# Cross-attention block on eight cores: low parts written in place, high parts in six slots of dead space, every place list replaced

## What was changed

The low part of a half unit's weights is written over the weights themselves (`kv_l` lies over `raw_kv`). The high parts get six slots of half a unit over `enc_tok` and `w_qkv`, which are dead after the self-attention's values and the turned encoder rows are made. The same 24 fills (units 10 to 15) are split as before. The casts and the low parts no longer stand in fixed places (`SPLITS`, `LOWS`, and the block behind the cross-attention), but in lists of their own, and all other lists are replaced too. The fills stand 19 / 22 / 11 / 12 in the self, cross, wide and last stretch. Of the 12 casts, 3 stand in the cross-attention, 5 in the wide and 4 in the last part of the list; the encoder rows are split ahead of the first cast, between the two `context_norm` of the cross-attention. VectorE has a second `more()` in each wide step.

```diff
--- before.py
+++ after.py
@@ -36,7 +36,11 @@
 HEAD_RING, PT_RING = 8, 6
 EARLY_UNITS = 8
 SLOTS = 12
-SPLIT_FROM, RING_W = 10, 2
+RING_H = 6
+
+
+SPLIT = ((10, 0), (10, 1), (11, 0), (11, 1), (12, 0), (12, 1), (13, 0), (13, 1), (14, 0), (14, 1), (15, 0), (15, 1))
+LOW_DVE = ()
 LAG1, TAIL1 = 3, 5
 
 VEC = {}
@@ -57,23 +61,29 @@
 
 
 FILLS = {
-    "PE": [[2, 0, 1, 1, 0, 0, 0, 2, 0, 0, 1, 0, 1, 2, 1, 0, 0, 2, 2], [4, 0, 1, 1, 2, 0, 1, 2, 0, 0, 1, 0, 1, 2,
-        1, 4, 0, 1, 0, 0, 4], [1, 1, 1, 1, 1, 1, 1, 1, 1, 1, 1, 1, 0, 0, 0, 0, 0, 0, 0, 0, 0, 0, 4], [1, 1, 1,
-        1, 0, 0, 1, 1, 1, 1, 0, 0, 0, 0, 0, 0, 0, 0, 0, 0, 0, 0, 0]],
-    "ACT": [[0, 0, 1, 0, 0, 0, 0, 0, 1, 0, 0, 1, 0, 1, 0, 1, 1, 0, 1, 2], [0, 0, 1, 0, 0, 1, 0, 0, 1, 0, 0, 1, 0,
-        1, 0, 1, 0, 3, 0, 0, 2], [1, 0, 1, 0, 1, 0, 1, 0, 1, 0, 1, 0, 0, 0, 0, 0, 0, 0, 0, 0, 0, 0, 2], [1, 0,
-        1, 0, 0, 0, 1, 0, 1, 0, 0, 0, 0, 0, 0, 0, 0, 0, 0, 0, 0, 0, 0]],
-    "DVE": [[0, 0, 0, 0, 1, 0, 0, 0, 0, 0, 1, 0, 1, 1, 0, 1, 0, 1], [1, 1, 0, 0, 1, 0, 0, 1, 0, 0, 1, 0, 2, 1, 1,
-        1, 1, 1, 0], [2, 0, 0, 1, 0, 1, 0, 1, 0, 1, 0, 1, 0, 1, 0, 0, 0, 0, 0, 0, 0, 0, 0, 0], [1, 1, 0, 0, 1,
-        0, 1, 0, 0, 0, 1, 0, 1, 0, 0, 0, 0, 0, 0, 0, 0, 0, 0, 0, 0]],
-    "POOL": [[2, 0, 2], [5, 0, 1], [0, 2], [2, 0, 1], [0, 0, 0]]}
+    "PE": [[2, 0, 1, 2, 2, 1, 0, 3, 0, 0, 1, 0, 1, 1, 1, 1, 0, 2, 1], [4, 1, 1, 1, 1, 2, 0, 1, 0, 0, 1, 0, 0,
+        1, 1, 0, 4, 0, 1, 0, 3], [1, 1, 0, 0, 1, 1, 0, 0, 0, 0, 0, 0, 0, 0, 0, 0, 1, 1, 0, 0, 0, 1, 4], [1,
+        1, 0, 1, 1, 1, 0, 0, 0, 1, 0, 2, 1, 2, 0, 0, 0, 1, 0, 0, 0, 0, 0]],
+    "ACT": [[0, 1, 0, 1, 0, 1, 0, 1, 0, 0, 1, 1, 0, 0, 0, 1, 1, 0, 1, 0], [2, 0, 1, 0, 1, 0, 1, 0, 0, 0, 0, 1,
+        0, 0, 1, 0, 2, 0, 0, 0, 2], [2, 0, 0, 0, 0, 0, 0, 1, 0, 0, 0, 0, 0, 0, 0, 0, 0, 0, 1, 0, 0, 1, 1],
+        [0, 1, 0, 1, 0, 0, 1, 0, 0, 0, 0, 1, 0, 1, 0, 1, 0, 0, 0, 0, 0, 0, 0]],
+    "DVE": [[0, 0, 0, 0, 1, 0, 0, 0, 1, 0, 1, 1, 1, 1, 1, 0, 1, 0], [1, 1, 0, 1, 0, 1, 0, 0, 1, 0, 0, 0, 2, 0,
+        1, 1, 1, 1, 0], [1, 1, 0, 0, 0, 0, 0, 0, 0, 0, 0, 0, 0, 0, 0, 0, 0, 0, 0, 1, 0, 0, 0, 0, 0, 0, 0, 0,
+        0, 0, 0, 0, 0, 1, 0, 0, 0, 0, 0, 1, 0, 0, 0, 0, 0], [1, 0, 1, 0, 1, 0, 0, 0, 0, 0, 0, 0, 0, 0, 0, 0,
+        0, 0, 1, 0, 0, 1, 0, 0, 0, 0, 1, 0, 0, 0, 0, 0, 1, 0, 0, 1, 0, 0, 0, 0, 0, 0, 0, 0, 0, 0]],
+    "POOL": [[0, 2, 0, 0, 0, 0, 3, 0, 0, 1, 0, 0, 0, 0, 0, 0, 0, 0, 2], [0, 0, 0, 0, 0, 0, 0, 1, 1, 0, 0, 0, 0,
+        2, 0, 0, 0, 1, 0, 0, 0, 0, 0, 0, 0, 0], [0, 0, 0, 0, 1, 0, 0, 0, 0], [0, 0, 0, 0, 0, 0, 2, 0, 0]],
+    "DVE, high": [[0, 0, 0, 0, 0, 0, 0, 0, 0, 0, 0, 0, 0, 0, 0, 0, 0, 0], [0, 0, 0, 0, 0, 0, 0, 0, 0, 0, 0, 0, 0, 2,
+        0, 0, 0, 1, 0], [0, 1, 1, 0, 0, 0, 0, 0, 0, 0, 0, 0, 0, 0, 0, 0, 0, 1, 0, 0, 0, 0, 0, 0, 1, 0, 0, 0,
+        0, 0, 0, 0, 0, 0, 1, 0, 0, 0, 0, 0, 0, 0, 0, 0, 0], [0, 1, 0, 0, 0, 0, 0, 0, 0, 0, 0, 0, 0, 0, 0, 0,
+        0, 1, 0, 0, 0, 0, 0, 2, 0, 0, 0, 0, 0, 0, 0, 0, 0, 0, 0, 0, 0, 0, 0, 0, 0, 0, 0, 0, 0, 0]],
+    "POOL, low": [[0, 0, 0, 0, 0, 0, 0, 0, 0, 0, 0, 0, 0, 0, 0, 0, 0, 0, 0], [0, 1, 0, 0, 0, 0, 0, 0, 0, 0, 0, 1, 0,
+        0, 0, 1, 0, 0, 1, 0, 0, 2, 0, 1, 0, 0], [0, 0, 0, 0, 0, 0, 0, 1, 0], [1, 0, 0, 0, 0, 0, 1, 2, 0]],
+}
+POOL_PLACES = 8
 MLP_PARTS = 4
 RING_KV, RING_VB = 8, 4
 RING_Q, RING_O = 8, 7
-
-SPLITS = {2: (12, 0), 3: (12, 1), 6: (13, 0), 7: (13, 1), 10: (14, 0), 11: (14, 1), 16: (15, 0), 17: (15, 1)}
-
-LOWS = ((0, 0, 0), (0, 0, 2), (0, 0), (3, 0, 1), (0, 0, 0))
 
 
 def build(nc, x_in, enc_in, mask_self, mask_cross, consts, vec_in, row_in, w_qkv_in, w_ao_in, w_q_in, w_kv_in,
@@ -110,16 +120,26 @@
         encT = sb("encT", [P, KD, S])
         w_up, w_down = sb("w_up", [P, KD, FF]), sb("w_down", [P, NF, D])
 
+
+        stack.append(ExitStack())
         raw_kv = sb("raw_kv", [P, RING_KV, 4 * D])
+        stack.pop().close()
+        kv_l = sb("kv_l", [P, RING_KV, 4 * D], f32r)
         raw_vb = sb("raw_vb", [P, RING_VB, 2, 2 * HD1])
         v_bias = sb("v_bias", [P, RING_VB, 2 * HD1])
         keys = [sb("keys0", [P, EARLY_UNITS, 2, SP])]
         vals = [sb("vals0", [P, EARLY_UNITS, KT, 2 * HD1])]
 
 
+
+        encTh, encTl = sb("encTh", [P, KD, S], f32r), sb("encTl", [P, KD, S], f32r)
         stack.append(ExitStack())
-        enc_tok = sb("enc_tok", [P, KT, D])
-        w_qkv, w_ao = sb("w_qkv", [P, KD, 3 * D]), sb("w_ao", [P, KD, D])
+        enc_tok, w_qkv = sb("enc_tok", [P, KT, D]), sb("w_qkv", [P, KD, 3 * D])
+        stack.pop().close()
+        kv_h = sb("kv_h", [P, RING_H, 2 * D], f32r)
+
+        stack.append(ExitStack())
+        w_ao = sb("w_ao", [P, KD, D])
         w_q, w_kv, w_co = sb("w_q", [P, KD, D]), sb("w_kv", [P, KD, 2 * D]), sb("w_co", [P, KD, D])
         mask = [sb(f"mask{a}", [P, S]) for a in range(2)]
         pen = [sb(f"pen{a}", [P, S]) for a in range(2)]
@@ -151,9 +171,6 @@
         vals.append(sb("vals1", [P, SLOTS - EARLY_UNITS, KT, 2 * HD1]))
 
 
-        encTh, encTl = sb("encTh", [P, KD, S], f32r), sb("encTl", [P, KD, S], f32r)
-        kv_h, kv_l = sb("kv_h", [P, RING_W, 4 * D], f32r), sb("kv_l", [P, RING_W, 4 * D], f32r)
-
 
 
 
@@ -183,7 +200,7 @@
 
         m_up, m_gelu, m_down = sem("m_up"), sem("m_gelu"), sem("m_down")
 
-        enc_hi, enc_lo, kv_hi, kv_lo = (sem(n) for n in ("enc_hi", "enc_lo", "kv_hi", "kv_lo"))
+        enc_hi, enc_lo, kv_hi, kv_lo, kv_lo2 = (sem(n) for n in ("enc_hi", "enc_lo", "kv_hi", "kv_lo", "kv_lo2"))
         q_scaled, vb_diff, kb, f_mm, f_key, f_val = (sem(n) for n in (
             "q_scaled", "vb_diff", "kb", "f_mm", "f_key", "f_val"))
 
@@ -232,6 +249,14 @@
         def weights_of(u, c):
 
             return slice(c * 2 * D, (c + 1) * 2 * D)
+
+        def low_part(i):
+
+            u, c = SPLIT[i]
+            return (t[:, u % RING_KV, weights_of(u, c)] for t in (kv_l, raw_kv))
+
+        def lows_before(i, by_dve):
+            return sum((half in LOW_DVE) == by_dve for half in SPLIT[:i])
 
         def fill_bank(p):
             return bank[6 + p % 2]
@@ -347,22 +372,20 @@
         @block.gpsimd
         def _(pool):
             room, filled = places("POOL"), [0]
-            low_room, split = (n for part in LOWS for n in part), [SPLIT_FROM]
+            low_room = places("POOL, low")
+            lows = (i for i in range(len(SPLIT)) if SPLIT[i] not in LOW_DVE)
 
             def more():
                 for _ in range(next(low_room)):
-                    for c in range(2):
-                        split_lo(split[0], c)
-                    split[0] += 1
+                    split_lo(next(lows))
                 for _ in range(next(room)):
-                    value_bias(filled[0] + 1)
+                    value_bias(filled[0])
                     filled[0] += 1
 
-            def split_lo(u, c):
-                at = weights_of(u, c)
-                pool.wait_ge(kv_hi, 2 * (u - SPLIT_FROM) + c + 1)
-                pool.tensor_tensor(kv_l[:, u % RING_W, at], raw_kv[:, u % RING_KV, at], kv_h[:, u % RING_W, at],
-                                   ALU.subtract).then_inc(kv_lo, 1)
+            def split_lo(i):
+                pool.wait_ge(kv_hi, i + 1)
+                low, weights = low_part(i)
+                pool.tensor_tensor(low, weights, kv_h[:, i % RING_H, :], ALU.subtract).then_inc(kv_lo, 1)
 
             def layer_norm(c):
                 t = ln_tile(c)
@@ -397,27 +420,28 @@
             pool.wait_ge(init, 1)
             for c in range(KT):
                 layer_norm(c)
-            value_bias(0)
             for a, part in enumerate(PART):
-                more()
+                for _ in range(POOL_PLACES):
+                    more()
                 if a == 0:
                     add_bias(0)
+                    more()
                 layer_norm(a + 2)
-                more()
+                for _ in range(POOL_PLACES):
+                    more()
                 add_bias(a + 1)
                 more()
-
+                more()
             layer_norm(4)
-            more()
+            for _ in range(POOL_PLACES):
+                more()
             add_bias(3)
-            more()
-
             for ph, part in enumerate(WIDE):
-                more()
+                for _ in range(POOL_PLACES):
+                    more()
                 layer_norm(5 + ph)
                 more()
                 add_bias(4 + ph)
-                more()
 
 
         @block.scalar
@@ -602,8 +626,16 @@
         @block.vector
         def _(dve):
             room, filled = places("DVE"), [0]
+            high_room, high = places("DVE, high"), [0]
 
             def more():
+                for _ in range(next(high_room)):
+                    if high[0] == 0:
+                        encoder_high()
+                        encoder_low()
+                    split_hi(high[0])
+                    split_lo(high[0])
+                    high[0] += 1
                 for _ in range(next(room)):
                     unit_value(filled[0])
                     filled[0] += 1
```

(67 more changed lines are left out.)

## The computation

```python
# first layer
x = hidden_states + attention(q, k, v, ltor_mask) @ w_ao + b_ao
x = x + attention(q2, k2, v2, cross_mask) @ w_co + b_co
x = x + gelu(layernorm(x) @ w1 + b1) @ w2 + b2
# second layer, for i in (1, 2): B=4, D=256, H=16, K=128, F=1024
qh = (layer_norm(x) @ wq + bq).reshape(b, q_len, H, K)
kh = (kv_in @ wk + bk).reshape(b, t, H, K)      # plus one bias key
vh = (kv_in @ wv + bv).reshape(b, t, H, K)      # plus one bias value
logits = einsum('bqhk,bthk->bhqt', qh, kh) / sqrt(K)
x = x + einsum('bhqt,bthk->bqhk', softmax(logits), vh).reshape(...) @ wo + bo
# last MLP
x = x + gelu(layer_norm(x) @ w_fc1 + b_fc1) @ w_fc2 + b_fc2
```

## Where the time went without the edit

| what | value |
|---|---|
| median of 3 runs | 185.43 us (184.07 to 186.48) |
| profiled execution, its own time | 185.47 us |
| span of its slowest core (core 1) | 183.7 us, granted clock 1.000 |
| spans of the eight cores | 181.1 to 183.7 us |
| TensorE matmul busy | 173.6 us, 95% |
| VectorE, ScalarE, GpSimd busy | 53%, 53%, 21% |
| chain that ended last | TensorE 88%, VectorE 4%, no visible cause 3%, ScalarE 2%, GpSimd 1% |
| TensorE waits in the trace, all | 7.7 us in 12 waits |
| fills in the self / cross / wide / last stretch | 15 / 25 / 16 / 8 |

### One profiled run, no edit

One profiled execution on the slowest core, in us unless ns is written; L12 is line 12 of the kernel. 1 busy time (PEld: TensorE's weight loads), 2 busy tenths in 40 slices (PEclk: granted clock), 3 DMA queues, 4 the chain that ended last, 5 costly groups with the idle time before them and its releaser, 6 DMA issues.

```text
span 183.7 us, 3754 instructions; the slowest of 8 cores (181.1 to 183.7 us)
## 1 busy us (share of the span) xinstructions
PE 173.6 (95%) x1242; PEld 151.8 (83%) x1242; DVE 97.0 (53%) x303; ACT 96.6 (53%) x258; POOL 39.3 (21%) x58
## 2 busy tenths in 40 slices
PE   7899897999999999999999999999988999999894
PEld 7877685888787887987989999988977999988792
DVE  2349940243997225974695557633496454560400
ACT  3157984243689553533365465673345555676250
POOL 4203110061321003784050503501251000000300
PEclk9999999999999999999999999999999999999999
DMA  4899699887998306995000568849300069100000
GB/s 119 249 355 242 197 343 314 306 248 247 265 336 296 129 4 114 284 274 192 0 0 0 116 200 269 274 124 223 123 0 0 0 131 347 41 0 4 0 0 29
DMA packets 16194, 29.36 MB, mean 160 GB/s; under 512 B 1456, under 2 KB 7344, under 8 KB 16176
## 3 DMA queue, kind: packets, MB, share of 16 engines
q1 hardware_dynamic: 15888, 28.97, 52.3%
q10 hardware_dynamic: 288, 0.16, 0.3%
HBM read 29.00 MB, written 0.13 MB: 159 GB/s over the span
## 4 chain that ended last, share of the span: by engine, by line
PE 88%; DVE 4%; issue 3%; ACT 2%; POOL 1%; DVEq 0%; ACTq 0%; POOLq 0%
PE bank L892 13%; PE bank L889 13%; PE quad L1088 8%; PE quad L1101 8%; PE bank L1135 7%; PE bank L1123 7%; PE quad L1110 4%; PE quad L1065 4%; PE bank L1002 4%; PE bank L959 4%; PE bank L1073 4%; PE quad L944 2%; PE bank L974 2%; PE bank L920 2%; PE bank L908 1%
## 5 line engine op out<-in xcount | busy, mean ns | idle before, releaser
L456 ACT ACTIVATE keys<-bank,vec 128x256 f32<-128x256 f32 x32 | 15.2, 474 | 22.7 <-PE bank L889 22.4
L775 DVE TENSOR_REDUCE nm<-quad 128x1 f32<-128x257 f32 x32 | 13.6, 424 | 21.3 <-PE quad L1101 21.0
L564 ACT ACTIVATE pt<-quad 128x256 f32<-128x256 f32 x32 | 12.3, 383 | 20.7 <-PE quad L1110 20.7
L642 DVE TENSOR_TENSOR vals<-bank,v_bias 128x256 f32<-128x256 f32 x32 | 13.3, 416 | 17.1 <-PE bank L892 15.6
L364 POOL TENSOR_TENSOR kv_l<-raw_kv,kv_h 128x512 fp32r<-128x512 f32 x12 | 15.8, 1327 | 29.9 <-DVE kv_h L650 29.9
L892 PE MATMUL bank<-raw_kv,encT 128*128 128x256 f32 x80 | 21.3, 389 | 0.4 <-DVE vals L642 0.4
L889 PE MATMUL bank<-encT,raw_kv 128*128 128x256 f32 x80 | 20.9, 384 | 0.0
L1088 PE MATMUL quad<-hT,raw_q 128*128 128x128 f32 x128 | 19.7, 277 | 0.0
L1135 PE MATMUL bank<-raw_o,c 128*128 128x256 f32 x64 | 19.3, 384 | 0.0
L570 ACT ACTIVATE pr<-quad,nm 128x257 f32<-128x257 f32 x32 | 15.1, 472 | 7.6 <-DVE nm L775 7.6
L1101 PE MATMUL quad<-keys,qT 128*128 128x257 f32 x64 | 19.1, 379 | 0.0
(11 more groups left out here) (108 smaller groups left out, 341.4 us busy)
## 6 DMA issues: line engine op xcount, KB each, us to landing
raw_kv<-in_kv SPq DMA_DIRECT2D x16, 512.0 KB, 10.8
raw_vb<-in_vb SPq DMA_DIRECT2D x16, 256.0 KB, 9.4
raw_q<-in_q SPq DMA_DIRECT2D x16, 256.0 KB, 5.1
raw_o<-in_o SPq DMA_DIRECT2D x16, 256.0 KB, 4.8
w_up<-in_w SPq DMA_DIRECT2D x1, 1024.0 KB, 14.1
w_down<-in_w SPq DMA_DIRECT2D x1, 1024.0 KB, 19.2
w_up<-in_wf SPq DMA_DIRECT2D x4, 256.0 KB, 5.5
w_down<-in_wf SPq DMA_DIRECT2D x4, 256.0 KB, 6.3
```

The costliest lines, as they stand in the source:

```text
L456: act.activation(unit_keys(u)[:, r, 0:S], fill_bank(p)[:, 0:S], ACT.Identity, bias=col("bk", 2 * u + r), scale=1.0).then_inc(f_key, 1)
```

## Measured

Change in run time: -2.9%.

The changed kernel takes 180.40 us (median of 4 runs, 179.29 to 180.72), the kernel before 185.86 us on the same chip (184.07 to 186.48). The ratio is 0.9711, with a 95% interval of 0.9628 to 0.9793: 5.5 us faster. The slowest core's span went from 183.7 to 178.5 us, at the same clock of 1.000.

What follows compares the result with a forecast made beforehand. The prediction took TensorE, one queue that hardly pauses, to bound the kernel. Wins of about 3 us less costs of 0.7 us gave 2.3 us, from 185.4 to about 183.1 us, range 180.9 to 186.2 us.

Steps and rivals of the forecast that it cites:

- the tails: Tail of the wide part: one fill there may save another 0.5 us.
- the first layer norm ahead of the wide attentions: Layer norm behind the first MLP: only three fills instead of four stand under it, a cost of 0.5 us.
- That only pauses can be won: All of TensorE's list: the same 40 plain and 24 split fills at 0.86 and 0.71 us in any stage.
- The opening of the last part: Early last attention: fills put into two steps without one win a 1.3 us wait and some 0.5 us of slow restart.
- The self-attention: Self-attention: four more fills there against a stretch losing about 1.2 us, including a 0.7 us wait for a turned tile.
- The encoder split in the cross-attention: Between the cross-attention's two context norms: the encoder split and two casts nearly fit, costing another 0.2 us or so.
- the way to a slower kernel: Cross-attention: split and casts take 5 us of VectorE, later work is over 2 us late, pauses open elsewhere; kernel 186.5 us.
- That the other wide steps run without a pause: Wide steps: they already run without a pause, so fewer fills in them win nothing.

## Looking back

### Why the prediction was wrong

The kernel became 5.5 us faster (185.86 to 180.40 us, ratio 0.9711) where 2.3 us was forecast, with 180.9 us as the lower end of the range. The mechanism, closed pauses of TensorE, was right. Two terms of the sum failed: the tails, put at 0.5 us, gave 1.38 us, and the first layer norm ahead of the wide attentions, put at a loss of 0.5 us, gave 0.27 us. A slip in the addition took off another 0.5 us.

**The main cause of the measured outcome.** TensorE does the same matmuls at the same cost (0.86 us for a plain fill, 0.71 us for a split one, before and after) and pauses less. With the fills taken off each stretch, the eight cores' medians show 1.78 us won from the first to the last query of the last part, 1.38 us in the self-attention, 0.96 us in the tail of the wide part and the layer norm behind it, 0.42 us in the last tail, and 0.49 us in all the rest, most of it at the layer norm ahead of the wide part (0.27 us) and in the wide steps (0.18 us). That is 5.0 us. The other 0.4 us of the measured 5.5 us stand in no stretch of these traces, which are one execution each. The memory layout alone, with every old list, took 185.74 us (ratio 1.0035, 0.9991 to 1.0078): it wins nothing itself. By the waits in the code it lets casts be made earlier and fills be held back later, which was not tried with the old layout. With the old ring of two units the cast of unit 14, in step 10 of the wide part, waits for the last fill of unit 12, so no fill of unit 12 can stand in the steps behind it.

**That only pauses can be won, since the fills cost the same everywhere.** Right. This is the mechanism: the old kernel on the new memory layout, with only casts, low parts, fills and one of GpSimd's value biases moved, took 181.37 us (ratio 0.9788, 0.9722 to 0.9854).

**The opening of the last part, 1.3 us of wait and 0.5 us of slow restart.** Right in size, 1.78 us, and in part by luck: the cause given, two steps without a fill, was 1.1 us of it. Moving the two casts and low parts of unit 15 away from this opening, with the fills left alone, shortened the stretch by 0.70 us; moving two fills from its steps 0 and 4 to the empty steps 2 and 3, with no cast near, shortened it by another 1.07 us; putting the changed kernel's fills of steps 1 to 3 three steps later, with no cast near, lengthened it by 1.2 us. VectorE was held by two casts of 0.41 us and by two softmax multiplications of 0.66 and 0.85 us, which take 0.35 us when GpSimd does not run beside them.

**The self-attention, 1.2 us.** Nearly right: 1.38 us, from 21.94 to 20.56 us. Four traced kernels with the old places lie between 21.7 and 22.3 us there, four with the new between 20.6 and 20.9 us. With these lists and those of the cross-attention alone moved, on the new layout, the kernel took 183.92 us (ratio 0.9915, 0.9875 to 0.9954).

**The tails, 0.5 us.** Mis-sized, and the largest miss. The forecast counted one fill in the wide part's tail; the new list has three more there than the old one (steps 14, 15 and 19), and one in the last tail. These four fills won 1.38 us: 0.96 us in the wide part's, of which only 0.5 us was forecast, and 0.42 us in the last part's, which was left out although the new list has one fill there, in step 15. Moving such fills in the kernel with the new layout and the earlier casts, otherwise with the old lists, won 0.79 and 0.42 us (183.62 us, against 184.68 us without them). I read the tail's pauses off the visible waits, 0.4 us in 2 cases before, and these show only a part: from 117.41 to 126.67 us of the old profile TensorE was busy for 9.06 of 9.26 us, and yet 1 us lay open there. One place is the turn of a head and the context product behind it (timeline of TensorE before):

```profile
120.09 0.38 PE L1110 MATMUL quad<-const,pn 128*128 128x128 f32 x2
120.31 0.61 PE L1123 MATMUL bank<-pt,vals 128*128 128x128 f32 x4
...
121.19 0.38 PE L1110 MATMUL quad<-const,pn 128*128 128x128 f32 x2
121.75 0.68 PE L1123 MATMUL bank<-pt,vals 128*128 128x128 f32 x4 [0.18 <-ACT c L577]
```

The first context starts 0.22 us behind its turn, the second 0.56 us, since ScalarE is behind with its copies: 0.34 us lost, of which the view calls 0.18 us a wait. The other place is the last output product, which waits for the copy of the last context; its piece of the chain took 0.70 us before and 0.43 us after, where a fill stands ahead of it. In the chain of the changed kernel, a fill and the last output product:

```profile
119.92 0.71 PE bank L933 x6
120.63 0.43 PE bank L1176 x2
```

The Trainium skill, in "Perfetto Trace Analysis", section "Identifying the Most-Contended Engine", calls the matmul busy share a poor measure of how close TensorE is to its limit, because its instructions are pipelined. This case agrees: 98% busy in a tail from which 1 us of 10.3 was taken.

**Three fills instead of four under the first layer norm, a loss of 0.5 us.** Wrong in sign. The stretch without its fills went from 0.69 to 0.42 us. Before, the fourth fill did not end in time: it waited for VectorE, which wrote the normalised rows first and emptied the bank behind them, started at 83.67 us and held the transposes of the layer norm back to 84.64 us, though the rows had been ready since 83.28 us (timelines of VectorE and of TensorE before):

```profile
82.87 0.41 DVE L632 TENSOR_SCALAR xn<-x_acc,mean_var,rstd 128x256 f32<-128x256 f32 x1 [0.95 <-POOL rstd L372]
83.19 0.42 DVE L642 TENSOR_TENSOR vals<-bank,v_bias 128x256 f32<-128x256 f32 x1
```

```profile
83.67 1.13 PE L892 MATMUL bank<-raw_kv,encT 128*128 128x256 f32 x4 [0.43 <-DVE vals L642]
84.64 0.38 PE L853 MATMUL quad<-const,xn 128*128 128x128 f32 x2
```

After, TensorE waits 0.26 us for the rows. I had counted four times 0.86 us against the layer norm's latency and had not looked at what the fourth waited for.

**The encoder split in the cross-attention, 0.2 us lost, and the way to a slower kernel, 5 us of VectorE there.** Neither came. The three casts and the subtraction took 1.8 us (63.50 to 65.31 us) and VectorE still waited 1.10 us for TensorE. The durations I had used, 1.49 and 1.64 us, were those beside GpSimd's subtractions of 128x512; alone they are 0.42 and 0.69 us. The stretch of the cross-attention and the MLP stayed the same, 17.95 and 17.93 us.

**That the other wide steps run without a pause, so that taking fills out of them wins nothing.** Off by 0.18 us from the first to the last query.

**The sum.** The terms 1.2, 1.3, 0.5 and 0.5 us make 3.5 us, not the 3 us written down; the net should have been 2.8 us by its own terms. The stretches show 5.0 us, 2.2 us more: the tails (0.9), the first layer norm (0.8), and the self-attention, the cross-attention and the wide steps (0.2 each). The spread of 1.6 us between cores in the self-attention leaves some tenths of this open.

### What to carry to other kernels

Where one in-order engine is the bottleneck and has movable work, take that work off every stretch and compare what is left with the cost of a stretch without a pause; visible waits understate it. Put the movable work where a result is being copied or a pipeline opens, and keep the helper engines' big instructions out of the opening steps of a softmax pipeline. A buffer layout that wins nothing by itself can still be what lets the work be placed there.

### What the runs showed of the hardware that I had not expected

Some VectorE instructions that meet a GpSimd subtraction of 128x512 do not get slower in proportion but end shortly behind it. Two multiplications of 0.35 us took 0.66 and 0.85 us, and both ended 0.15 us behind the subtraction. The split of the encoder rows took 1.49 and 1.64 us instead of 0.42 and 0.69 us, and its two instructions ended 0.3 and 0.5 us behind one. Others are not held: a maximum over scores in PSUM and a value half copied from PSUM took their usual time while a subtraction ran (134.33 to 135.61 us and 136.44 to 137.70 us, timeline of VectorE before):

```profile
134.50 0.43 DVE L775 TENSOR_REDUCE nm<-quad 128x1 f32<-128x257 f32 x1 [0.24 <-PE quad L1101]
...
136.68 0.40 DVE L642 TENSOR_TENSOR vals<-bank,v_bias 128x256 f32<-128x256 f32 x1
```

The Trainium skill, in "SBUF — State Buffer", section "SBUF: two separate sides", has GpSimd and certain VectorE instructions take a shared port pair as an exclusive lock for a whole instruction. The end times of the held instructions here agree with it.

In the self-attention the changed kernel has one pause that depends on a DMA. The bias of the output row is made on GpSimd behind a `v_bias` that waits for its load; on the slowest core this `v_bias` started 3.5 us later than on core 0 (37.49 against 34.03 us), VectorE waited 3.95 us, and TensorE waited 1.4 us for the normalised rows. None of the other seven cores waited over 0.8 us at once for such rows. Timelines of GpSimd and VectorE, slowest core:

```profile
37.49 0.72 POOL L412 TENSOR_TENSOR v_bias<-raw_vb 128x256 f32<-128x256 f32 x1 [6.36 <-DMA raw_vb<-in_vb]
38.18 0.72 POOL L406 TENSOR_TENSOR x_bias<-x_acc,rows 128x256 f32<-128x256 f32 x1
```

```profile
38.93 0.42 DVE L707 TENSOR_TENSOR x_acc<-x_bias,bank 128x256 f32<-128x256 f32 x1 [3.95 <-POOL x_bias L406]
```
